# Logits, top-2 pick and placing moved to the middle of VectorE's step, one step later

## The edit

On VectorE the block of logits, pick and placing goes from the end of step t, for tile c = t-2, to the place between the mean squares and the digits, for tile d = t-3. The scatter on GpSimd goes one step later, and TensorE gets a wait for the ranks' bank before the logits' matmuls, which matters where the transposes of x have ended.

```diff
@@ GpSimd
-                    if 0 <= t.k - 8 < TILES:
-                        scatter(t.k - 8)
+                    if 0 <= t.k - 9 < TILES:
+                        scatter(t.k - 9)
 
                 steps(pool, step, AHEAD, BEHIND)
-                for k in range(TILES + BEHIND - 8, TILES):
+                for k in range(TILES + BEHIND - 9, TILES):
                     scatter(k)
@@ VectorE
                     b, c, n, f, g = t + -1, t + -2, t + 1, t + 2, t + 3
+                    d = t + -3
...
                         nc.vector.tensor_scalar(ms[:, k4], ssq[:, k4], 1 / D, EPS, ALU.mult, ALU.add).then_inc(d_ms.sem, 1)
+                    if d.real():
+                        after(dve, full["g"], d, None, core.vector_waits)
+                        nc.vector.tensor_scalar(top.lg[:, d.k % U, 0:8], bank("g")[:, 0:8], 1 / WS, None, ALU.mult)\
+                            .then_inc(drained["g"].sem, 1)
+                        if d.k % U == U - 1:
+                            after(dve, drained["g"], d)
+                            top.pick(dve, d.k // U)
+                            pl.counted(dve, d.k // U)
+                        if d.k >= U and d.k % U == 1:
+                            placed(d.k // U - 1)
                     if f.real():
                         digits(f)
...
                         minus_max(n, 0)
                         minus_max(n, 1)
-                    if c.real():
-                        after(dve, full["g"], c, None, core.vector_waits)
-                        nc.vector.tensor_scalar(top.lg[:, c.k % U, 0:8], bank("g")[:, 0:8], 1 / WS, None, ALU.mult)\
-                            .then_inc(drained["g"].sem, 1)
-                        if c.k % U == U - 1:
-                            after(dve, drained["g"], c)
-                            top.pick(dve, c.k // U)
-                            pl.counted(dve, c.k // U)
-                        if c.k >= U and c.k % U == 1:
-                            placed(c.k // U - 1)
@@ TensorE
                     if c.real():
                         after(pe, drained["x2"], c)
                         free("g", c)
+                        q = (c.k - 1) // U - 1
+                        if q >= 0 and (c.k - 1) % U == 1:
+                            pe.wait_ge(ranks.drained(q), ranks.n_out(0, q))
                         if c.k >= U and c.k % U == 1:
                             pl.tensor(pe, c.k // U - 1, ranks, c.k // U - 1)
```

## The program it belongs to

```python
xn = rms(hidden_states, g1)
q = (xn @ qgroup(w_q).T).reshape(B, S, H, HD).transpose(0, 2, 1, 3)
k = (xn @ qgroup(w_k).T).reshape(B, S, KVH, HD).transpose(0, 2, 1, 3)
v = (xn @ qgroup(w_v).T).reshape(B, S, KVH, HD).transpose(0, 2, 1, 3)
k = qgroup(k)
...
v = qgroup(v)
scores = jnp.einsum('bhqd,bhkd->bhqk', q, k) / np.float32(np.sqrt(HD))
```

## Baseline

| what | value |
|---|---|
| median of 3 runs | 2411.36 us (2410.53 to 2414.49) |
| the profiled execution's own time | 2412.72 us |
| its span | 2410.8 us |
| VectorE busy over the span | 1497.8 us (62%) |
| TensorE busy over the span | 1747.7 us (72%) |
| first and last read of logits on VectorE | 1263.5 and 1739.0 us |
| from 1400 to 1500 us, busy: TensorE, VectorE, ScalarE, GpSimd | 85.92, 81.96, 77.56, 74.48 us |
| VectorE idle before the 32 reads of logits | 32.8 us |

### Its profile

How to read it: one execution, slowest core, us unless ns; L and a number is a source line. 1 busy time by engine, 2 the same in 40 slices (tenths; PEclk the granted TensorE clock), 3 DMA queues, 4 the chain that set the end, 5 groups by cost and what they waited for, 6 DMA issues and landing times. The chain is left out here.

```text
span 2410.8 us, 51808 instructions
## 1 busy us (share of the span) xinstructions
PE 1747.7 (72%) x17030; PEld 1340.3 (56%) x17031; DVE 1497.8 (62%) x3281; ACT 1356.2 (56%) x3466; POOL 1321.9 (55%) x1483
## 2 busy tenths in 40 slices
PE   2889996555547746785289888888659999999940
PEld 1567674333336634564156666666448888878830
DVE  3777773888976667777577888788433333333333
ACT  2667662466646656763378777777424444444420
POOL 5556464386854478861266677777523333333356
PEclk9999997677768868997599999999879999999975
DMA  3766551513345541202000000000074111111124
GB/s 118 202 167 175 154 143 25 207 51 134 133 161 189 199 152 44 78 19 83 9 1 1 10 19 18 15 19 14 35 261 159 44 35 35 44 35 35 39 74 148
DMA packets 145941, 209.82 MB, mean 87 GB/s; under 512 B 78176, under 2 KB 104928, under 8 KB 139488
## 3 DMA queue, kind: packets, MB, share of 16 engines
q1 hardware_dynamic: 120704, 149.24, 19.5%
q0 software_dynamic: 13824, 37.77, 4.9%
q10 hardware_dynamic: 11232, 20.45, 2.5%
HBM read 109.84 MB, written 97.57 MB: 86 GB/s over the span
## 5 line engine op out<-in xcount | busy, mean ns | idle before, releaser
L2792 POOL TENSOR_TENSOR ex_ul<-ex_u,ex_uh 128x256 f16<-128x256 f32 x273 | 182.7, 669 | 377.6 <-ACT ex_uh L2836 377.6
L2888 DVE SCALAR_TENSOR_TENSOR ex_u<-ex_silu,ex_scales,bank 128x256 f32<-128x256 f32 x273 | 130.8, 479 | 228.1 <-ACT ex_silu L2831 197.8
L2836 ACT CAST ex_uh<-ex_u 128x256 f16<-128x256 f32 x273 | 110.5, 405 | 209.3 <-DVE ex_u L2888 197.9
L988 POOL TENSOR_SCALAR ew_stage<-ew_stage,ew_lowest,ew_highest 128x128 f32<-128x128 f32 x216 | 188.1, 879 | 40.7 <-ACT ew_stage L980 29.7
L2831 ACT ACTIVATE ex_silu<-bank,ex_scales 128x256 f32<-128x256 f32 x273 | 129.3, 474 | 66.4 <-PE bank L221 50.1
L219 PE MATMUL bank<-ex_weights,ex_uh 128*128 x546 | 149.0, 273 | 24.2 <-POOL ex_ul L2792 24.1
L2952 PE MATMUL bank<-ex_xh,ex_weights 128*128 128x256 f16 x546 | 149.7, 274 | 14.9 <-issue 5.6
L2953 PE MATMUL bank<-ex_xl,ex_weights 128*128 128x256 f16 x546 | 149.3, 273 | 0.0
L219 PE MATMUL bank<-ex_xh,ex_weights 128*128 128x256 f16 x546 | 149.2, 273 | 0.0
L220 PE MATMUL bank<-ex_xl,ex_weights 128*128 128x256 f16 x546 | 149.1, 273 | 0.0
L221 PE MATMUL bank<-ex_xh,ex_weights 128*128 128x256 f16 x546 | 149.1, 273 | 0.0
(11 more groups left out here) (467 smaller groups left out, 6350.5 us busy)
## 6 DMA issues: line engine op xcount, KB each, us to landing
qr<-a_qr SPq DMA_DIRECT2D x32, 1024.0 KB, 4.9
ew_stage<-in_L_ffn_w SPq DMA_DIRECT2D x24, 896.0 KB, 6.2
wx<-ew_turned SPq DMA_DIRECT2D x8, 2240.0 KB, 10.1
ex_weights<-wx SPq DMA_DIRECT2D x8, 2240.0 KB, 8.8
a_srel<-qr SPq DMA_DIRECT2D x64, 256.0 KB, 4.8
f_xn<-routed_rows SPq DMA_DIRECT2D x39, 256.0 KB, 2.9
expert_rows_out<-f_silu_and_u SPq DMA_DIRECT2D x39, 256.0 KB, 2.2
ex_rows<-routed_rows ACTq DMA_DIRECT2D x39, 256.0 KB, 2.7
```

Of the source, the lines that this page charges most:

```text
L988: self.core.nc.gpsimd.tensor_scalar(x, x, self.col(self.lo, j)[:, g:g + 1], self.col(self.hi, j)[:, g:g + 1], ALU.max, ALU.min).then_inc(s ...
L2792: nc.gpsimd.tensor_tensor(ul[:, j % SL, :], uu[:, j % SL, :], uh[:, j % SL, :], ALU.subtract)\
L2888: nc.vector.scalar_tensor_tensor(uu[:, j % SL, :], sil[:, j % SL, :], sc[:, j // FB, FB + j % FB:FB + j % FB + 1], bk.tile(("p", j))[:, MT ...
```

## Expected

VectorE's order of work, handed back and forth with ScalarE and TensorE, sets the pace. Gains of 19 to 26 us in full steps and perhaps 2 us at the end, less 4 to 6 us, gave 2392 us, range 2380 to 2407.

## On the chip

Change in run time: -0.42%.

The kernel after takes 2401.36 us (median of 5 runs, 2400.05 to 2401.76) against 2411.36 us before (median of 5, 2406.18 to 2416.67). The ratio is 0.9958, 95% interval 0.9943 to 0.9973, so it is faster by 0.42%. The profiled execution has a span of 2399.7 us against 2410.8 us.

What follows compares the result with a forecast made beforehand.

Steps and rivals of the forecast that it cites:

- TensorE's clock: Around the output projection: bursts at step end leave TensorE at clock 0.50 and VectorE idle 1.41 us; mid-step this should shrink.
- Bursts in the idle time before the digits: Mid-step on VectorE: each burst first uses up 0.97 us idle; about 2.9 us of placing and 1.3 us of pick remain.
- The costs before, 4.6 and 3.1 us, and one gain for thirteen bursts: Placing and pick at step end, estimated costs; 1.5 to 2 us back a burst, 19 to 26 us over thirteen.
- The term for contention and TensorE's new waits: TensorE's transposes of x wait for the mid-step logits and rank reads; with contention, 4 to 6 us taken off the gain.
- Plain steps: Steps without a burst: little of the end-of-step wait can be won, since the low parts wait for ScalarE's copy anyway.
- The other side: TensorE's new wait costs 0.4 us in 29 full steps and idles it 3 us each placing: 2420 us; slower 0.06.
- The end of the block: End of the loop: placing of the last but one chunk leaves the path, perhaps 2 us more won.

## Review

### Why the prediction was right in direction and range, and where its steps missed

The forecast was 2392 us, range 2380 to 2407, faster; measured were 2401.4 us against 2411.4 us before. The direction and the range held, but the gain was about half of the 19 us forecast, and it came from other places. A burst below is one of the two groups of small operations that were moved: the pick of the two largest logits, or placing (gates and slots). A plain step is one without a burst. Sums of the loop are over 27 steps with six bursts of each kind. In the profiled executions these steps won 5.3 us, the end of the block 5.0 us and what lies ahead of the loop 0.6 us. That the range held is in part luck: it allowed gains from 4 to 31 us, the bursts in the loop gave far less than forecast, and the end of the block more.

- **The main cause, TensorE's clock.** The forecast said that a burst at the end of VectorE's step starves TensorE, which comes back at its low level and makes the next residual late by 1.41 us, and that this would shrink mid-step. That holds and is more than the whole gain in the loop: 9.3 us won, against 4.1 us that the bursts became dearer. Before, the granted clock was 0.50 behind a 3.00 us gap, and six steps took 1.27 to 1.68 us longer; after, there are a gap of 2.37 us before the transposes of x and one of 1.30 us before the output projection, the clock stays at 1.00 and a plain step takes 14.47 us. Two runs show the cause. The kernel before with 24 unused matmuls in the gap behind each placing took 2402.6 us (ratio 0.9961): all six steps behind its placings took 14.48 to 14.53 us. The kernel after with placing alone put back took 2410.6 us (0.9992), the gain gone; in its profiled execution one and the same gap of 2.57 us was followed by a step of 15.92 us where the clock fell and of 14.47 us where it did not.
- **Bursts in the idle time before the digits.** The forecast let each burst first use up 0.97 us of idle and so cost only 2.9 us (placing) and 1.3 us (pick). This step failed. Over a plain step placing costs 4.1 us and the pick 2.4 us mid-step, against 3.9 and 1.9 us at the end: the bursts in the loop became 4.1 us dearer in sum, not cheaper.
- **The costs before, 4.6 and 3.1 us, and one gain for thirteen bursts.** The rows of the two bursts give 4.18 and 3.29 us, less 1.0 to 1.4 us; the forecast's figures come out only with the next step's idle for the low clock added (1.41 and 1.25 us there). Measured with that idle, placing cost 5.3 us on average before, for the clock fell behind five of six. The pick cost only 2.1 us, for it fell behind one of six, and that was the pick whose rows the forecast was worked out from. So six placings won 6.9 us (1.2 us each, forecast 1.5 to 2) and six picks lost 1.7 us (forecast 1.5 to 2 us won each). With the pick alone put back to the end of the step, but the logits read mid-step, the kernel took 2395.9 us, 5.5 us less than after: a pick step takes 15.6 us there, 17.0 mid-step and 16.4 before.
- **The term for contention and TensorE's new waits, 4 to 6 us in all, was sized far too small.** Mid-step GpSimd makes its query multiplications, and three small operations of placing lasted 1.30, 0.97 and 1.92 us instead of about 0.2 us. With those multiplications cut to one column, the placing step fell from 18.58 to 14.96 us and the kernel from 2401.4 to 2383.0 us. Six such steps of 3.6 us are some 22 us in which VectorE is held up. Not all of it is new: the two operations that make the digits, 1.69 and 1.65 us in such a step of the kernel before, take 0.69 us each behind such a placing, as GpSimd is then idle. The Trainium skill, "SBUF — State Buffer", section "Who interferes with whom", says that a VectorE instruction with two inputs in SBUF contends with a GpSimd instruction that reads SBUF, and that a reduce never does. The trace agrees: the stretched three have two SBUF inputs, while the reduces between them took 0.19 us each and the rank read from PSUM 0.19 us.
- **Plain steps.** The forecast said that little could be won there since ScalarE's copy ends last. Right: 14.45 us before, 14.47 after, though a wait of 30.9 us in sum all but vanished from the list of waits. In its place VectorE waits 37.4 us for that copy, where it waited 6.4 us before.
- **The other side.** The way to 2420 us was that TensorE's new wait for the logits' read would cost 0.4 us in every step and 3 us at each placing. The waits are there (9.3 us for the logits, 14.2 us for the ranks in all), but the plain step did not grow, and 2.37 us of idle at placing did not bring the clock down. The attention residual in each placing step, though, now waits 0.70 to 0.76 us for the output projection.
- **The end of the block.** Forecast as perhaps 2 us, measured 5.0 us: 7.2 us are won up to the last residual, where placing no longer stands ahead of it and TensorE's clock is low in one projection instead of two (what each gives was not measured apart). 2.2 us are given back in GpSimd's queue, where the scatter that goes one step later leaves two more of 1.27 us each at the end.

### What to carry to other kernels

A burst on one engine is priced also by what it does to the others: here the 3 us gap that placing left on TensorE was followed by the low clock, which cost 1.4 to 1.7 us more, and the two shorter gaps after the change were not. A price read from one burst need not hold for the others: the pick that was read was the only one of six with the low clock behind it. Before small operations go into another engine's idle time, look at what GpSimd does at that moment, for an operation of 0.16 us can last as long as GpSimd's multiplication beside it. And undo the parts one at a time: of the two bursts moved together one won and the other lost.

### What the runs showed that was not expected

- One and the same idle time does not always bring the clock down. With placing put back, 2.57 us of idle ahead of the same matmuls was followed by a granted clock of 0.63 in one cycle and of 1.00 in another. In the kernel before, one gap of 2.10 us behind a pick was followed by the low clock and four of 2.09 to 2.13 us were not. At the end of the block even the kernel after has the clock at 0.62 (1706 to 1710 us) behind 2.30 us of idle, though 2.37 us did not bring it down in the loop. What decides it is not shown.
- The times of the kernel before ran from 2404.09 to 2418.98 us (18 runs), those of the kernel after from 2400.05 to 2401.76 us (5 runs). The clock behind bursts can be a part of that, but not all of it: the profiled executions of the six kernels reach the 27 steps between 1246.9 and 1253.3 us, before any of the changes acts, and the kernel with GpSimd's multiplications cut ran from 2376.52 to 2384.08 us with no low clock behind a burst in its profile.
- An operation of VectorE on 4 columns lasted 1.92 us beside a GpSimd multiplication of 128x1024, and ended within 0.02 us of it.
